# q and k levels of the cross part: from SBUF into the stacks without HBM, and batches entering three steps ahead

**Profiler page.** How to read it: one execution, slowest core, us unless ns; L and a number is a source line. 1 busy time by engine, 2 the same in 40 slices (tenths; PEclk the granted TensorE clock), 3 DMA queues, 4 the chain that set the end, 5 groups by cost and what they waited for, 6 DMA issues and landing times.

```text
span 419.5 us, 9272 instructions
## 1 busy us (share of the span) xinstructions
PE 368.6 (88%) x3206; PEld 165.5 (39%) x3206; DVE 343.9 (82%) x881; ACT 269.2 (64%) x620; POOL 167.6 (40%) x298
## 2 busy tenths in 40 slices
PE   3628849999999999999999899988999999999954
PEld 2313313333333434333333344334555455545421
DVE  4568846999999999999999985357999999999952
ACT  2322136888888888888887776644665566655542
POOL 1875321434323432434310010113666666566533
PEclk9999999999999999999999999999999999999995
DMA  4497795876666658686365001201342233223220
GB/s 128 122 190 155 148 198 146 184 175 163 153 147 144 170 126 176 124 184 149 92 125 126 4 20 39 58 20 41 85 110 72 73 102 106 73 74 101 74 61 25
DMA packets 61173, 46.82 MB, mean 112 GB/s; under 512 B 19174, under 2 KB 56504, under 8 KB 61128
## 3 DMA queue, kind: packets, MB, share of 16 engines
q1 hardware_dynamic: 59876, 45.65, 46.6%
q10 hardware_dynamic: 1252, 0.59, 0.5%
HBM read 27.84 MB, written 17.92 MB: 109 GB/s over the span
## 4 chain that ended last, share of the span: by engine, by line
PE 62%; issue 7%; DVE 7%; ACT 7%; DMA 6%; SPq 4%; POOL 4%; ACTq 0%; POOLq 0%; DVEq 0%
PE psum L664 12%; PE psum L621 12%; PE psum L800 7%; PE psum L834 4%; PE psum L812 4%; DMA pairs<-qk_levels 3%; PE psum L838 3%; ACT probs L971 3%; PE psum L860 2%; PE psum L649 2%; DVE neg_max L1207 2%; PE psum L681 2%; PE psum L853 2%; POOL qk_f L513 2%; POOL qk_rest L519 2%
## 5 line engine op out<-in xcount | busy, mean ns | idle before, releaser
L1207 DVE TENSOR_REDUCE neg_max<-psum 128x2 f32<-128x512 f32 x256 | 167.6, 683 | 23.1 <-PE psum L621 22.6
L971 ACT ACTIVATE probs<-psum 128x512 f32<-128x512 f32 x256 | 148.9, 599 | 44.7 <-PE psum L649 42.4
L621 PE MATMUL psum<-stacks 54*128 54x256 bf16 x512 | 101.8, 292 | 19.4 <-DMA stacks<-aug_pairs 6.1
L649 PE MATMUL psum<-stacks 56*128 56x256 bf16 x512 | 99.5, 280 | 0.3
L664 PE MATMUL psum<-probs,v_cols 128*32 128x256 f32 x1024 | 83.1, 396 | 1.1 <-ACT pv_out L908 0.5
L621 PEld LDWEIGHTS psum<-stacks 54*128 54x128 bf16 x512 | 30.3, 96 | 99.1 <-issue 50.7
L1338 DVE TENSOR_REDUCE neg_max_f<-psum 128x4 f32<-128x512 f32 x64 | 43.6, 688 | 18.6 <-PE psum L838 18.4
L544 POOL TENSOR_SCALAR_AFFINE_SELECT probs_f<-probs_f 128x512 f32<-128x512 f32 x64 | 40.8, 651 | 24.8 <-ACT probs_f L1095 22.0
L513 POOL TENSOR_TENSOR qk_f<-qk_raw,mask_all 128x512 f32<-128x512 f32 x16 | 20.3, 1272 | 70.6 <-ACT qk_raw L908 70.6
L1095 ACT ACTIVATE probs_f<-psum 128x512 f32<-128x512 f32 x64 | 36.4, 595 | 4.7 <-PE psum L853 3.8
L519 POOL TENSOR_TENSOR qk_rest<-qk_f,qk_levels 128x512 f32<-128x512 f32 x16 | 18.8, 1178 | 36.2 <-ACT qk_levels L908 36.2
(11 more groups left out here) (127 smaller groups left out, 564.6 us busy)
## 6 DMA issues: line engine op xcount, KB each, us to landing
stacks<-pairs SPq DMA_DIRECT2D x32, 384.0 KB
pairs<-qk_levels SPq DMA_DIRECT2D x31, 192.0 KB, 2.2
pairs<-qk_levels SPq DMA_DIRECT2D x31, 128.0 KB, 2.2
qf_levels<-qf_lev SPq DMA_DIRECT2D x32, 96.0 KB, 1.9
qf_stack<-qf_levels SPq DMA_DIRECT2D x16, 192.0 KB, 2.8
xs<-in_x SPq DMA_DIRECT2D x16, 128.0 KB, 4.2
ctx<-in_ctx SPq DMA_DIRECT2D x16, 128.0 KB, 2.2
mask_all<-in_mask_Bx1x_fk SPq DMA_DIRECT2D x16, 128.0 KB, 4.0
```

The source lines that it names most:

```text
L621: last = mm(psum[:, bank_max[b.times(H, h) % len(bank_max)], t * C:(t + 1) * C], stacks[first:first + MAX_X, b.slot(RING), 0, h // 2, t * ...
L649: last = mm(psum[:, bank_exp[h % 2], t * C:(t + 1) * C], stacks[first:first + ROWS_X, b.slot(RING), 1, h // 2, t * P:(t + 1) * P], stacks[ ...
L971: nc.scalar.activation(probs[:, quad % 2, j, :], psum[:, bank_exp[e % 2], :], ACT.Exp)\
L1207: v.tensor_reduce(out=neg_max[:, nxt.slot(), h % 2, h // 2 * PT:(h // 2 + 1) * PT], in_=psum[:, bank_max[nxt.times(H, h) % len(bank_max)], ...
```

**Timings so far.**

- time, median of 3 runs: 423.61 us (420.51 to 424.57)
- profiled execution: 421.22 us, span 419.5 us
- TensorE busy: 368.6 us (88%)
- VectorE busy: 343.9 us (82%)
- ScalarE busy: 269.2 us (64%)
- GpSimd busy: 167.6 us (40%)
- DMA: 61173 packets, 46.82 MB, 109 GB/s of HBM traffic over the span
- TensorE busy in the first nine of 40 slices (tenths): 3 6 2 8 8 4 9 9 9

**Task.**

```python
# cross part, per batch: target = layernorm(x), source = ctx, 128 channels, 256 positions
q = Wq @ target + bq; k = Wk @ source + bk; v = Wv @ source + bv     # 16 heads x 8 rows x 256
dot = einsum('bhdt,bhds->bhts', q, k) / sqrt(8)
mask2 = mask[:, :, :, None] * mask[:, :, None, :]
dot = mask2 * dot - (1 - mask2) * 1e6
amap = softmax(dot, -1) * mask2
x = x + tanh(g_xattn) * einsum('bhts,bhds->bhdt', amap, v)
# then the causal part: x = x + tanh(g_ffn) * ffn(layernorm(x), W_gate, W_qkv)
```

**Modification.** The tensor `pairs` and the two passes through HBM go. As soon as a level of q or k of a batch is made, it is sent from SBUF to SBUF, with one transfer for each pair and side that holds it, twelve of 64 KB per batch. For this the order of rows in a half changes: row r of the eight rows of a head takes eight neighbouring partitions (six pairs, an aug row, and a row that is zero, one or a maximum), so that a stack has 62 rows for the maxima and 64 for the exponentials. The aug rows become eight per half (the last two a zero and a one row), still read from HBM; the other fixed rows are filled once at the start by four transfers of ScalarE's queue. Batches enter three steps ahead instead of four, and the schedule has one step fewer.

```diff
-    MAX_X = NP * (DX + 1)
-    ROWS_X = MAX_X + MAX_LEVELS
+    ROWS_X = DX * DX
+    MAX_X = ROWS_X - MAX_LEVELS
+    AUG, FREE = NP, NP + 1
...
-        LEVEL_DMAS = len(Q_RUNS) + len(K_RUNS)
-        STACK_DMAS = 2 + 4
+        STACK_DMAS = 2 * NP + 4
...
-            for s in range(-4, B + 2):
+            for s in range(-3, B + 2):
                 cross_step(Batch(s))
...
         def entering(s):
-            return [s + 4] if live(s + 4) else []
+            return [s + 3] if live(s + 3) else []
...
+        def fill_pairs(eng, b, side, level):
+            for n in range(NP):
+                if PAIRS[n][side] == level:
+                    eng.dma_start(stacks[n:P:DX, b.slot(RING), side], qk_levels[:, b.slot(), side, level, :])\
+                        .then_inc(stack_in[b.slot(RING)], DMA)
+
+        def fill_aug(eng, b):
+            for par in range(2):
+                for side in range(2):
+                    eng.dma_start(stacks[par * HALF + AUG:(par + 1) * HALF:DX, b.slot(RING), side],
+                                  aug_pairs[b.index][side].unsqueeze(1).to_broadcast([DX, HP, C]))\
+                        .then_inc(stack_in[b.slot(RING)], DMA)
...
-            def write_levels(b):
-                sp.wait_ge(S["qk_low"], b.times(1, 1))
-                for pair, level, n in Q_RUNS:
-                    sp.dma_start(pairs[b.index][0, pair:pair + n].rearrange("n d r h c -> (d r h) n c"),
-                                 qk_levels[:, b.slot(), 0, level:level + n, :]).then_inc(levels_out[b.slot()], DMA)
-                if b.c > 0:
-                    write_k_levels(sp, b)
-            def load_stack(b):
-                reached(sp, S["scores_exp"], b, H, H - RING * H)
-                sp.wait_ge(levels_out[b.slot()], b.uses(LEVEL_DMAS * DMA, LEVEL_DMAS * DMA))
-                for par in range(2):
-                    first = par * HALF
-                    sp.dma_start(stacks[first:first + NP * DX, b.slot(RING)].rearrange("p s h c -> p s (h c)"),
-                                 pairs[b.index][:, :, :, par].rearrange("s n d h c -> (n d) s (h c)"))\
-                        .then_inc(stack_in[b.slot(RING)], DMA)
...
+            def fill_stack(b):
+                own = range(1 if b.c == 0 else 2)
+                reached(sp, S["scores_exp"], b, H, H - RING * H)
+                if b.c > 0:
+                    fill_aug(sp, b)
+                sp.wait_ge(S["qk_high"], b.times(2, 2))
+                for side in own:
+                    fill_pairs(sp, b, side, 0)
+                if b.c == 0:
+                    sp.wait_ge(S["aug_written"], AUG_DMAS * DMA)
+                    fill_aug(sp, b)
+                sp.wait_ge(S["qk_mid"], b.times(2, 2))
+                for side in own:
+                    fill_pairs(sp, b, side, 1)
                 sp.wait_ge(S["qk_low"], b.times(1, 1))
+                for side in own:
+                    fill_pairs(sp, b, side, 2)
...
             def cross_step(s):
                 if s.c >= 0:
                     load_max(s)
-                    write_levels(s + 3)
-                if s.c >= -1:
-                    load_inputs(s + 6)
-                if s.c >= 0:
-                    load_stack(s + 3)
+                if s.c == -3:
+                    load_inputs(s + 5)
+                load_inputs(s + 6)
+                fill_stack(s + 3)
...
-                                    act.wait_ge(levels_out[last.slot()], last.uses(LEVEL_DMAS * DMA, LEVEL_DMAS * DMA))
+                                    act.wait_ge(stack_in[last.slot(RING)], last.uses(STACK_DMAS * DMA, STACK_DMAS * DMA, RING))
                                 act.wait_ge(S["qk_masked"], new.times(1, 1))
                             copy(qk_levels[:, new.slot(), n, 0, :], qk_f[:, n, :]).then_inc(S["qk_high"], 1)
```

More of the change, by code:

```diff
@@ L110, in flamingo_kernel @@
     NP = len(PAIRS)
-    MAX_X = NP * (DX + 1)
-    ROWS_X = MAX_X + MAX_LEVELS
-    assert T == P and C == PT * P and ROWS_X <= HALF and NP * DF == MAX_ROW
+    ROWS_X = DX * DX
+    MAX_X = ROWS_X - MAX_LEVELS
+    AUG, FREE = NP, NP + 1
+    assert T == P and C == PT * P and ROWS_X == HALF and NP * DF == MAX_ROW
+    assert NP + MAX_LEVELS == DX and HP == DX and P == 2 * DX * HP
     assert P // GROUPS >= 2 * DX + 2 and H == GROUPS * GROUPS
@@ L116, in flamingo_kernel @@
     FFN_SCALE = float(DF) ** -0.5
-    pairs = nc.dram_tensor("pairs", (B, 2, NP, DX, 2, HP, C), BF16).ap()
-    aug_pairs = nc.dram_tensor("aug_pairs", (B, 2, NP, C), BF16).ap()
+    aug_pairs = nc.dram_tensor("aug_pairs", (B, 2, DX, C), BF16).ap()
     qf_levels = nc.dram_tensor("qf_levels", (B, LEVELS, DF, H, T), BF16).ap()
@@ L185, in flamingo_kernel @@
         qf_stack = sb("qf_stack", [ROWS, RING, H, T], BF16)
-        one_rows = sb("one_rows", [MAX_LEVELS, HP * C], BF16)
+        aug_last = sb("aug_last", [B, 2, MAX_LEVELS, C], BF16)
+        zero_rows = sb("zero_rows", [DX, C], BF16)
+        one_row = sb("one_row", [1, C], BF16)
         neg_max = sb("neg_max", [P, 2, 2, HP * PT])
@@ L247, in flamingo_kernel @@
         x_loaded = [sem(f"x_loaded{i}") for i in range(2 * RING)]
-        levels_out = [sem(f"levels_out{i}") for i in range(2)]
         stack_in = [sem(f"stack_in{i}") for i in range(RING)]
@@ L255, in flamingo_kernel @@
         MAX_COLS = MAX_LEVELS * HP * PT
-        LEVEL_DMAS = len(Q_RUNS) + len(K_RUNS)
-        STACK_DMAS = 2 + 4
+        AUG_DMAS = 2 * LEVELS + 1
+        FILL_DMAS = 4
+        STACK_DMAS = 2 * NP + 4
         def schedule(cross_step, causal_step):
-            for s in range(-4, B + 2):
+            for s in range(-3, B + 2):
                 cross_step(Batch(s))
@@ L274, in moments_due @@
         def moments_due(s):
-            if s.c == -4:
+            if s.c == -3:
                 return [Batch(1), Batch(2)]
-            return [s + 6] if live(s + 6) else []
+            return [s + 5] if live(s + 5) else []
         K_AHEAD = 6
@@ L322, in _ @@
             load_x(3)
+            sp.wait_ge(S["fill_ready"], 3)
+            sp.dma_start(aug_pairs[:, :, NP:DX], aug_last[:, :, :, :]).then_inc(S["aug_written"], DMA)
             sp.wait_ge(S["aug_ready"], 1)
@@ L342, in load_inputs @@
                     load_x(b.c + 2)
-            def write_levels(b):
+            def fill_stack(b):
                 if not live(b):
                     return
-                sp.wait_ge(S["qk_low"], b.times(1, 1))
-                for pair, level, n in Q_RUNS:
-                    sp.dma_start(pairs[b.index][0, pair:pair + n].rearrange("n d r h c -> (d r h) n c"),
-                                 qk_levels[:, b.slot(), 0, level:level + n, :]).then_inc(levels_out[b.slot()], DMA)
-                if b.c > 0:
-                    write_k_levels(sp, b)
-            def load_stack(b):
-                if not live(b):
-                    return
-                reached(sp, S["scores_exp"], b, H, H - RING * H)
-                sp.wait_ge(levels_out[b.slot()], b.uses(LEVEL_DMAS * DMA, LEVEL_DMAS * DMA))
-                if b.c == 0:
-                    sp.wait_ge(S["aug_written"], 2 * LEVELS * DMA)
-                for par in range(2):
-                    first = par * HALF
-                    sp.dma_start(stacks[first:first + NP * DX, b.slot(RING)].rearrange("p s h c -> p s (h c)"),
-                                 pairs[b.index][:, :, :, par].rearrange("s n d h c -> (n d) s (h c)"))\
-                        .then_inc(stack_in[b.slot(RING)], DMA)
[L368 to L372, removed]
+                own = range(1 if b.c == 0 else 2)
[11 more added lines that the diff above has]
+                    fill_pairs(sp, b, side, 1)
+                sp.wait_ge(S["qk_low"], b.times(1, 1))
+                for side in own:
+                    fill_pairs(sp, b, side, 2)
             def load_max(b):
@@ L384, in cross_step @@
             def cross_step(s):
-                if s.c < -1:
-                    load_inputs(s + 6)
[L387 to L394, removed]
                 if s.c >= 0:
                     load_max(s)
-                    write_levels(s + 3)
-                if s.c >= -1:
-                    load_inputs(s + 6)
-                if s.c >= 0:
-                    load_stack(s + 3)
+                if s.c == -3:
+                    load_inputs(s + 5)
+                load_inputs(s + 6)
+                fill_stack(s + 3)
                 if s.c == 1:
@@ L447, in _ @@
             for i in range(2):
-                sp.wait_ge(levels_out[i], B // 2 * LEVEL_DMAS * DMA)
                 sp.wait_ge(f_levels_out[i], B // 2 * PT * DMA)
-            sp.wait_ge(S["aug_written"], 2 * LEVELS * DMA)
+            sp.wait_ge(S["aug_written"], AUG_DMAS * DMA)
             sp.wait_ge(out_written, B * DMA)
@@ L462, in _ @@
             chain(nc.gpsimd.memset(half_power[:, :], -0.5))
+            nc.gpsimd.memset(zero_rows[:, :], 0.0).then_inc(S["fill_ready"], 1)
+            nc.gpsimd.memset(one_row[:, :], 1.0).then_inc(S["fill_ready"], 1)
```

(65 more changed lines are left out.)

**Outcome.** The edit cost 2.7% of the run time.

The changed kernel took 434.15 us (median of 4 runs, 432.34 to 435.16) against 422.16 us before: ratio 1.027, 95% interval 1.023 to 1.031. It is slower; the forecast was 414 us. The profiled execution took 435.16 us, its span is 433.4 us.

What follows compares the result with a forecast made beforehand. TensorE was taken as nearly always busy mid-run, so only the fill at the start could move: 423.6 - 6 (first wait) - 5.4 (maxima's wait) + 1.9 (one more batch projected beside full TensorE), about 414 us, range 407.5 to 420.

Steps and rivals of the forecast that it cites:

- the fill: Start of the run, before TensorE is nearly always busy: two waits for transfers shrink, by 6 us and 5.4 us.
- The first matmul on the stacks: Start, batch 0: without the HBM write, wait and read back, the stacks land 6 us earlier than for the matmul at 29.73.
- Ten issues: Sync queue, batch 0: about 0.5 us per level transfer, 0.33 per aug; last issued at 20.5 us, landed at 23 to 24.
- The wait for the first maxima: Start, batch 0's row maxima: queue free when they are ready, about 15 us after the first matmul; the 5.4 us go.
- a batch's 16 transfers: Sync queue, each step: 16 issues instead of 12, about 7.5 us of a 13 us step, done as next maxima are ready.
- The way to the other side that the forecast named: Late small transfers hold back the next maxima; TensorE waits about 1 us in each of 15 steps: 429 us; no separate chance.
- A time slower by over 1%: Whole kernel: outcome slower than before by over 1%, chance 0.07.
- The cost of a batch more beside full engines: Batches enter a step later, so one more is projected while TensorE is full: K, q and v add about 1.9 us.

**Why the prediction was wrong.**

**The main cause.** The change made the sync queue's issue time the limit, and put a badly spread transfer into the start. Per batch the changed kernel issues twelve level transfers in 7.64 us and four aug transfers (the mask's rows) in 2.49; with the maxima (1.42) and the inputs (0.34 + 0.43 + 0.43) that is 12.8 us in steps of 13.15. The queue takes everything in program order, so the row maxima come out late and TensorE waits: 4.25 us at 61.7 us, 2.65 at 92.8, 1.5 at 242.5. (For the second the profile names no releaser; there the maxima stood behind the weights' transfer too, and a like wait went when the weights were moved.) The profiled execution grew by 13.9 us. 6.0 of them are there when batch 0's maxima are transposed; 2.7 are won back by batch 2, where the fill is shorter; the step from batch 2 to 3, with the wait at 92.8 us and a granted clock of 0.65 behind it, costs 4.3; the nine steps to batch 12 cost 0.7, the three to batch 15, with the wait at 242.5, 4.0, and the end 1.5. With two transfers fewer per batch, the same bytes in wider ones, the ratio fell from 1.027 to 1.018; with the maxima put ahead in the queue's order, also to 1.018. With the constant rows spread over sixteen rows it fell to 1.013. All of these together, with the weights' load moved behind a batch's maxima (which changed nothing when it was added), made the kernel 1.4% faster than before, 415.61 us.

**The first matmul on the stacks was to come 6 us earlier; it came 6.0 us later.** The forecast's sum had no term for the four transfers that lay the constant rows into the stacks, although the text on the change names them: 512 KB, sent as seven rows and as one row. Beside and behind them the six small writes of the sync queue took 14.0 us to issue, where they had taken 2.6, so that batch 0's ten transfers, which by the forecast's own figures could start at about 16 us, started at 27.62. From 10 to 13 us the DMA engines were 0.44 busy at 49 GB/s. With the same bytes in transfers of sixteen rows they were 0.75 busy, the six writes took 6.2 us, and the first matmul came at 28.21 us instead of 35.69. The constant rows also held ScalarE's queue, and the first projection was copied at 16.88 us instead of 9.94; but the sync queue issues without a gap from 10.7 to 34.1 us, so the late copy did not set the matmul.

The Trainium skill, "DMA: Bandwidth & Descriptors", section "Why a DMA increments its semaphore by 16 and not by 1", says that a transfer runs on the largest number of engines up to 16 that divides its slowest dimension larger than one on both sides. By that rule seven rows take seven engines, 0.44 of sixteen, and sixteen rows all of them. The traces agree in the direction, 0.44 against 0.75 from 10 to 13 us, but do not show the number: other transfers ran in that stretch, the share from 13 to 16 us was 0.31, and no view shows single engines.

**The rest of that term was sized too low.** Ten issues were to take about 4.5 us (0.5 us for a level transfer, 0.33 for an aug transfer, from the transfers before). They took 0.64 and 0.62 us, 6.4 us in all, and even with the rows spread the writes and input loads ahead of them let them start only at about 20 us. The first matmul then came at 27.4 to 28.2 us, not at 23 to 24, and a quarter of the packets for the constant rows changed nothing in that.

**The wait for the first maxima was to vanish; 4.25 us of 5.4 stayed.** The forecast had the maxima ready 15 us after the first matmul (14.9 measured), with the sync queue free by then. But with the same sizes of an issue it put a batch's 16 transfers at 7.5 us, where they took 10.1; batch 0's maxima, transposed at 50.61 us, were issued at 58.44. The queue, which before stood 46.5 us waiting for maxima between 60 and 200 us, had 0.4 us of such waits left. The way to the other side that the forecast named, level transfers that hold the next maxima back, at 429 us, was what happened to this term; only the waits fell in three steps, 8.4 us in all, not in every one. A time slower by over 1% had been given a chance of 0.07.

**The cost of a batch more beside full engines** was set at 1.9 us. The first step in which only the changed kernel still has a batch entering, from batch 12's maxima to batch 13's, took 13.14 us against 11.66 before, 1.5 us more, and the same in the kernel that is faster than before. This term was about right.

**A wait taken away did not return its time while the queue was full.** With the constant rows spread and the maxima ahead, the kernel was 9.5 us ahead of the one before at batch 2 and 2.6 us ahead at batch 12: 421.57 us. Removing its last long wait (2.7 us) made one step 3.7 us shorter and left the median at 421.48. Only fewer issues brought the gain out: the kernel with these edits and two issues fewer per batch is 9.1 us ahead of the one before at batch 2 (the forecast gave the fill 11.4) and still 8.7 at batch 12, and gives back 1.5 to the last batch's entering and 1.5 at the end. Its 415.61 us lie close to the forecast, but for a kernel with four things changed that the forecast did not have.

The 1.5 us at the end lie after the last batch's maxima, in the changed kernel as in the faster one. In both, the granted clock is 0.66 to 0.67 in the stretch from 20 to 15 us before the end, between TensorE's levels of 2.4 and 1.2 GHz (1.00 and 0.50); in the 5 us ahead of it TensorE was busy for 2.0. Before the change the clock was 1.00 there, with 3.5 us busy ahead of it, and fell only later, to 0.56 from 10 to 5 us before the end. What lowers it was not tested.

**What to carry to other kernels.**

Add up the issue times of a queue over one step, at the duration of the new transfers' own shape, and hold the sum against the step; a pass through memory that goes may be paid for in issues. Look for the queue's waits for its producers: where they vanish, suspect that the queue is the limit, and that a wait removed elsewhere will not show in the time; taking an issue away tests it. Constants that are laid down once still have to be costed, by the number of rows that their transfer has as well as by their bytes, and by what they do to the transfers issued beside them.

**What the runs showed of the hardware that was not expected.**

An aug transfer of eight rows that lie eight partitions apart took 0.58 us to issue (median of 64), where six neighbouring rows took 0.32; one of sixteen such rows took 0.60. Twice the rows and bytes in one transfer so cost 0.02 us more. Which property of the pattern costs it was not tested.

The Trainium skill, "DMA: Bandwidth & Descriptors", section "Issuing engines are not separate DMA queues", calls the time for issuing usually small beside the transfer. Here one issue of a level transfer took 0.60 us, against 2.0 us until it had landed (medians of the kernel with only the two issues fewer), but 16 such issues per batch stood one behind another and filled 10.1 us of a 13.15 us step of the changed kernel, while the DMA engines were 0.37 busy from 60 to 200 us. For the queue the sum of the issues counts, and the measurement decides.

With the queue full, the times scattered: 417.34 to 423.13 us in ten runs of the kernel with the constant rows spread and the maxima ahead, 418.96 to 423.52 with the weights later as well. With two issues fewer per batch on top, four runs lay between 415.54 and 415.69 us. That the full queue scatters them is not shown: the kernel before, whose queue had time to wait, lay between 419.64 and 424.07 in nineteen runs.
